# Two chained cross-attentions: a first body rearranged on all engines, one-column matmuls for layer 2's column dots, and a moved output tile at the end

## The edit

In the first body the DMA order, the order of work on PE, ACT, DVE and POOL, and the PSUM banks are changed: the key weight of layer 1 comes ahead of its query weight, wqk products are made block by block between the transposes, the spread of u0 moves behind the first projection, one block of scores comes ahead of the spread of the row terms, and the dots of layer 2 are divided among other work. The column dots of layer 2 (three 128x512 dots on DVE, with a transposed spread of betaq) become 12 one-column matmuls between the Wo products of wvo block 1, on the query bias laid down one element per partition. In the last but one body the front's last two tiles (pr 2, pr 3) come ahead of the back's weighing; in the last body late 3 lies between the two transposes of the probabilities.

```diff
-PREP0 = tiles("wqT0", 4) + tiles("wkT0", 2) + tiles("wqk0", 2) + tiles("u0", 1)
-PREP1A = tiles("wqT1", 4) + tiles("wkT1", 2)
-PREP1B = tiles("wvT1", 2) + tiles("wqk1", 2) + tiles("q1", 1)
-PREP1C = [("u1", 0), ("wvo", 0), ("wvo", 1), ("bo1", 0)]
-
-PREP_BANKS = (7, 0, 1, 2, 3, 4, 5, 6, 7) + (0, 1, 2, 3, 4, 5) + (6, 7, 2, 3, 6) + (3, 6, 7, 4)
+PREP0 = tiles("wqT0", 4) + tiles("wkT0", 2) + tiles("wqk0", 2)
+PREP1A = tiles("wqT1", 4) + tiles("wkT1", 2) + tiles("wvT1", 2)
+PREP1B = tiles("wqk1", 2)
+PREP1C = [("wvo", 0), ("u1", 0), ("c1", 0), ("wvo", 1), ("bo1", 0)]
+
+PREP_BANKS = (7, 0, 1, 2, 3, 4, 5, 6) + (0, 1, 2, 3, 4, 5) + (2, 3, 6, 7) + (3, 1, 0, 5, 4)
...
-FIRST = insert_after(insert_after(insert_after(front_only(STEADY), ("y", 1), PREP1A + tiles("rb", 1)), ("s0", 1), PREP1B),
-                     ("pr", 3), PREP1C)
+FIRST = insert_after(front_only(STEADY), ("y", 1), tiles("u0", 1) + PREP1A)
+FIRST = insert_after(FIRST, ("s0", 0), tiles("rb", 1))
+FIRST = insert_after(FIRST, ("s0", 1), PREP1B)
+FIRST = insert_after(FIRST, ("pr", 3), PREP1C)
...
-LAST = insert_after(LAST, ("s1", 1), [("late", 3)])
+LAST = insert_after(LAST, ("pt", 0), [("late", 3)])
...
+            for c in range(KC):
+                sp.dma_start(wk0_sb[:, c, :], wk0[c * P:(c + 1) * P, :]).then_inc(wk0_loaded[c], 16)
             for k in range(KD):
                 sp.dma_start(wq0_sb[:, k, :], wq0[k * P:(k + 1) * P, :]).then_inc(wq0_loaded[k], 16)
-            sp.dma_start(wk0_sb[:], wk0.rearrange("(k p) e -> p k e", p=P)).then_inc(loaded["wk0"], 16)
...
+            with nc.allow_non_contiguous_dma("two vectors, one element per partition"):
+                for t, v in ((bq1_col, bq1), (bk1_col, bk1)):
+                    sp.dma_start(t[:], by_partition(v)).then_inc(bq1_loaded, 16)
...
+            def weight_product(it, L, wqT, wkT, k):
+
+                g, h = divmod(k, 2)
+                dst = begin(it, f"wqk{L}", g) if h == 0 else at((f"wqk{L}", g))
+                for e in range(KD):
+                    mm = pe.matmul(dst[:, h * C:(h + 1) * C], wqT[:, e, k * P:(k + 1) * P], wkT[:, e, :],
+                                   start=e == 0, stop=e == KD - 1)
+                if h == 1:
+                    end(mm, f"wqk{L}", g)
...
+                def wq_block(k):
+                    pe.wait_ge(wq0_loaded[k], 16)
+                    transposes(it, "wqT0", k, [wq0_sb[:, k, e * P:(e + 1) * P] for e in range(KD)])
+
+                def product_of_block(k):
+                    wait_emptied(pe, it, "wqT0", k)
+                    weight_product(it, 0, wqT0, wkT0, k)
+
                 pe.wait_ge(ident_ready, 2)
-                for k in range(KD):
-                    pe.wait_ge(wq0_loaded[k], 16)
+                for c in range(KC):
+                    pe.wait_ge(wk0_loaded[c], 16)
                     for e in range(KD):
-                        mm = pe.transpose(at(("wqT0", e))[:, k * P:(k + 1) * P], wq0_sb[:, k, e * P:(e + 1) * P],
-                                          ident[:])
-                        if k == KD - 1:
-                            end(mm, "wqT0", e)
-                transpose_kv(it, "wkT0", wk0_sb, loaded["wk0"])
-                weight_products(it, 0, wqT0, wkT0)
+                        g, h = divmod(e, 2)
+                        mm = pe.transpose(at(("wkT0", g))[:, (h * KC + c) * P:(h * KC + c + 1) * P],
+                                          wk0_sb[:, c, e * P:(e + 1) * P], ident[:])
+                        if c == KC - 1 and h == 1:
+                            end(mm, "wkT0", g)
+                warm_up(BANK["wqk0", 1], 2)
+                wq_block(0)
+                wq_block(1)
+                for g in range(2):
+                    wait_emptied(pe, it, "wkT0", g)
+                product_of_block(0)
+                wq_block(2)
+                product_of_block(1)
+                wq_block(3)
+                product_of_block(2)
+                product_of_block(3)
+
+            def spread_u0(it):
                 pe.wait_ge(u_ready, 1)
                 spread(it, "u0", terms[0])
...
+            def column_products1(it):
+
+                pe.wait_ge(bq1_complete, 1)
+                dst = begin(it, "c1")
+                weights = [wkT1[:, e, c * P:(c + 1) * P] for c in range(KC) for e in range(KD)]
+                weights += [bk1_col[:, e:e + 1].to_broadcast([P, P]) for e in range(KD)]
+                for n, w in enumerate(weights):
+                    c, e = divmod(n, KD)
+                    mm = pe.matmul(dst[:, c:c + 1], w, betaq[:, e:e + 1], start=e == 0, stop=e == KD - 1)
+                    if n < len(weights) - 1:
+                        yield
+                end(mm, "c1")
+                yield
+
             def prepare1c(it):
-
-                pe.wait_ge(u_ready, 2)
-                spread(it, "u1", terms[1])
                 for g in range(2):
                     wait_emptied(pe, it, "wvT1", g)
                 pe.wait_ge(loaded["wo1"], 16)
-                for c in range(KC):
-                    dst = begin(it, "wvo", c)
-                    end(product(dst[:], [(wvT1[:, h, c * P:(c + 1) * P], wo1_sb[:, h, :])
-                                         for h in range(KD)]), "wvo", c)
+                dst = begin(it, "wvo", 0)
+                end(product(dst[:], [(wvT1[:, h, 0:P], wo1_sb[:, h, :]) for h in range(KD)]), "wvo", 0)
+                pe.wait_ge(u_ready, 2)
+                spread(it, "u1", terms[1])
+                dst = begin(it, "wvo", 1)
+                small = None
+                for h in range(KD):
+                    mm = pe.matmul(dst[:], wvT1[:, h, P:2 * P], wo1_sb[:, h, :], start=h == 0, stop=h == KD - 1)
+                    if h == KD - 1:
+                        end(mm, "wvo", 1)
+                    small = small or column_products1(it)
+                    for _ in range(KC + 1):
+                        next(small)
                 pe.wait_ge(bvwo_ready, KD + 2)
...
+                    spread_u0(it)
                     prepare1a(it)
                 if it.back:
                     transpose_n(it)
                 if it.last:
                     apply(it, "late", 1, "pc", PC, WVO)
                 if begin_it:
+                    scores0(it, (0,))
                     spread_first_r0(it)
-                if it.front:
+                    scores0(it, (1,))
+                elif it.front:
                     scores0(it)
                 if begin_it:
                     prepare1b(it)
                     weigh0(it, 1)
                 if it.back:
                     scores1(it)
-                if it.last:
-                    apply(it, "late", 3, "pc", PC, WVO)
                 if it.front:
                     if begin_it:
                         pe.wait_ge(wv0_ready, 1)
                     apply(it, "pr", 1, "wc", WC, WV0)
                 if it.back:
                     transpose_probs(it, 0)
+                    if it.last:
+                        apply(it, "late", 3, "pc", PC, WVO)
                     transpose_probs(it, 1)
+                if it.before_last:
+                    apply(it, "pr", 2, "wc", WC, WV0)
+                    apply(it, "pr", 3, "wc", WC, WV0)
                 for b in range(2):
-                    if it.front:
+                    if it.front and not it.before_last:
                         apply(it, "pr", 2 + b, "wc", WC, WV0)
                     if it.back:
                         wait_emptied(pe, it, "pt", b)
                         apply(it, "out", j, "pc", PC, WVO)
...
                     act.activation(bvwo[:, h, :], wo1_sb[:, h, :], ACT.Copy,
                                    scale=bv1_col[:, h:h + 1]).then_inc(bvwo_ready, 1)
 
             def finish_first(it):
 
-                for b in range(2):
-                    round_bank(it, "wc", b, halves(WC[0], b))
+                prepare1b(it, (0, 1))
+                round_bank(it, "wc", 0, halves(WC[0], 0))
+                prepare1b(it, (2, 3))
+                round_bank(it, "wc", 1, halves(WC[0], 1))
                 for j in range(J):
                     bias_of_rows(it, j)
+                bv_wo(it, range(KD))
+                beta_terms(it, range(KD))
+                round_bank(it, "wvo", 0, WVO[0][:, 0, :])
+                copy_bank(it, "u1", 0, u_b[1][:])
                 next_row_terms0(it)
-                copy_bank(it, "u1", 0, u_b[1][:])
-                bv_wo(it)
-                round_bank(it, "wvo", 0, WVO[0][:, 0, :])
+                round_bank(it, "wvo", 1, WVO[0][:, 1, :])
                 row_terms(it, (0, 1), 0)
-                round_bank(it, "wvo", 1, WVO[0][:, 1, :])
...
                     add(0)
                     statistics(0)
+                    if not it.back:
+                        row_terms1(it, (2,))
                     add(1)
                 if it.back:
                     cut_pt(0)
+                    if it.last:
+                        output(it, 3, "late", before_last)
```

(155 more changed lines are left out.)

60 lines of the change are left out of this document (27 added, 33 removed).

## What the kernel has to compute

```python
# layer 1 (emb = x, latent = ctx)
q = emb @ Wq + bq ; k = latent @ Wk + bk ; v = latent @ Wv + bv
w = softmax(q @ k.T / sqrt(512), axis=queries)
x = w @ v + emb
x = (x - mean(x)) * rsqrt(var(x) + 1e-6) * gamma + beta
# layer 2 (query = x, key = ctx)
Q = x @ Wq + bq ; K = ctx @ Wk + bk ; V = ctx @ Wv + bv
out = x + softmax(Q @ K.T * 512**-0.5) @ V @ Wo + bo
```

## The kernel as it stood

| | before |
|---|---|
| time, median of 3 runs | 683.93 us (682.66 to 687.15) |
| the profiled execution | 682.88 us, its span 680.8 us |
| PE busy | 667.1 us (98%) |
| DVE busy | 520.4 us (76%) |
| ACT busy | 424.6 us (62%) |
| POOL busy | 490.3 us (72%) |
| PE idle before its work in the first 70 us | 7.1 us in 7 waits |
| PE idle before its work in the last 81 us | 3.2 us in 4 waits |
| granted TensorE clock, mean | 0.997 of full |

### One profiled run, no edit

One profiled execution on the slowest core, in us unless ns is written; L12 is line 12 of the kernel. 1 busy time (PEld: TensorE's weight loads), 2 busy tenths in 40 slices (PEclk: granted clock), 3 DMA queues, 4 the chain that ended last, 5 costly groups with the idle time before them and its releaser, 6 DMA issues.

```text
span 680.8 us, 12411 instructions
## 1 busy us (share of the span) xinstructions
PE 667.1 (98%) x4047; PEld 589.4 (87%) x4047; DVE 520.4 (76%) x1227; ACT 424.6 (62%) x1037; POOL 490.3 (72%) x394
## 2 busy tenths in 40 slices
PE   8988999999999999999999999999999999999987
PEld 6975888989898898889889888988989898898976
DVE  4889687877868787786878778796877779687765
ACT  2765666576666747666575766656566665666542
POOL 0566968769596877959687795968778695866762
PEclk9998999999999999999999999999999999999999
DMA  9902005050220505032050503104040401302003
GB/s 296 317 6 77 32 2 171 1 170 0 73 96 0 169 0 170 0 94 76 0 169 0 170 0 121 48 10 159 0 170 0 142 28 40 129 0 78 1 1 124
DMA packets 34657, 53.47 MB, mean 79 GB/s; under 512 B 4560, under 2 KB 12752, under 8 KB 34640
## 3 DMA queue, kind: packets, MB, share of 16 engines
q1 hardware_dynamic: 34640, 53.26, 23.7%
HBM read 36.44 MB, written 16.81 MB: 78 GB/s over the span
## 4 chain that ended last, share of the span: by engine, by line
PE 89%; DVE 5%; POOL 2%; ACT 1%; DMA 1%; issue 1%; SPq 0%; DVEq 0%; POOLq 0%
PE bank L418 77%; PE bank L425 12%; DVE n L898 1%; DMA bk_b<-in_L_xattn_bk_dram 1%; POOL n L1215 1%; DVE stats L1054 1%; POOL wq_sb L1221 1%; DVE x_even L1049 0%; DVE rb L981 0%; DVE xT_lo L874 0%; DVE n L1065 0%; POOL rstd L1227 0%; ACT bank L747 0%; ACT n L715 0%; SPq L322 0%
## 5 line engine op out<-in xcount | busy, mean ns | idle before, releaser
L1234 POOL TENSOR_TENSOR prod<-n,u_b 128x512 f32<-128x512 f32 x64 | 81.5, 1297 | 44.7 <-DVE n L1065 39.3
L872 DVE SCALAR_TENSOR_TENSOR y_lo<-bank,terms,y_hi 128x512 fp32r<-128x512 f32 x64 | 48.0, 749 | 62.8 <-ACT y_hi L665 62.8
L1273 POOL TENSOR_TENSOR r<-r,beta_b 128x512 f32<-128x512 f32 x60 | 76.0, 1298 | 0.0
L1266 POOL TENSOR_TENSOR r<-n,gamma_b 128x512 f32<-128x512 f32 x60 | 75.7, 1299 | 0.0
L665 ACT ACTIVATE y_hi<-bank,terms 128x512 fp32r<-128x512 f32 x64 | 43.9, 686 | 39.9 <-PE bank L418 39.9
L1227 POOL TENSOR_TENSOR rstd<-var_eps,minus_half 128x2 f32<-128x2 f32 x32 | 22.4, 699 | 63.5 <-DVE var_eps L1061 63.4
L667 ACT ACTIVATE pc_hi<-bank 128x512 fp32r<-128x512 f32 x32 | 19.2, 598 | 68.2 <-PE bank L418 68.2
L1038 DVE SCALAR_TENSOR_TENSOR r<-bank,rinv,r 128x512 f32<-128x512 f32 x60 | 44.8, 747 | 11.2 <-PE bank L418 11.2
L418 PE MATMUL bank<-wv_hi,wc_hi 128*128 128x512 f32 x128 | 51.6, 403 | 1.8 <-issue 1.8
L747 ACT ACTIVATE bank<-e,neg 128x256 f32<-128x256 f32 x64 | 29.9, 468 | 35.1 <-DVE neg L1000 35.1
L418 PE MATMUL bank<-xT_hi,wqk_hi 128*128 128x512 f32 x128 | 51.2, 400 | 0.0
(11 more groups left out here) (201 smaller groups left out, 2355.0 us busy)
## 6 DMA issues: line engine op xcount, KB each, us to landing
out_dram<-r SPq DMA_DIRECT2D x15, 1024.0 KB, 5.4
x_even<-in_x_dram SPq DMA_DIRECT2D x8, 1024.0 KB, 7.2
ctxn<-in_ctx_dram SPq DMA_DIRECT2D x16, 512.0 KB, 3.7
x_odd<-in_x_dram SPq DMA_DIRECT2D x8, 1024.0 KB, 7.0
rb<-r_rows SPq DMA_DIRECT2D x15, 256.0 KB, 3.8
wq_sb<-in_L_xattn_Wq_dram SPq DMA_DIRECT2D x4, 256.0 KB, 3.4
wk_sb<-in_L_xattn_Wk_dram SPq DMA_DIRECT2D x2, 512.0 KB, 6.8
wv_sb<-in_L_xattn_Wv_dram SPq DMA_DIRECT2D x2, 512.0 KB, 9.2
```

Of the source, the lines that this page charges most:

```text
L872: i = dve.scalar_tensor_tensor(dst, src, bias, high.bitcast(F32), ALU.add, ALU.subtract)
L1234: pool.tensor_tensor(prod[j % 2][:], N[:, j, :], u_b[1][:], ALU.mult).then_inc(prod_ready, 1)
L1266: pool.tensor_tensor(r[:, j, :], N[:, j, :], gamma_b[:], ALU.mult).then_inc(scaled_ready, 1)
L1273: pool.tensor_tensor(r[:, j, :], r[:, j, :], beta_b[:], ALU.add).then_inc(resid_ready, 1)
```

## Measured

New time over old: 0.9969, so close to no change.

The changed kernel took 681.77 us (median of 20 runs, 679.90 to 683.28), the kernel before 683.97 us (median of 20, 682.66 to 687.15). The ratio is 0.9969, with a 95% interval of 0.9960 to 0.9977: faster by 0.3%, 2.2 us, where 7.7 us were forecast. The profiled execution has a span of 679.4 us (before: 680.8).

A forecast was written before the change was run, and what follows sets the result against it. The prediction took PE to bound the kernel nearly everywhere. Gains of 7.8 us less 2 us for a new wait, about 6, plus 1.7 us at the end made 7.7 us: 676.2 us expected, range 673.0 to 681.5 us.

The forecast's parts named there:

- Earlier start of the wqk products: First body: wqk products start on PE while the last weight block is still arriving, estimated to gain 2 us.
- The wait of 1.80 us for the wc lows: First body: splitting the dots on DVE should remove PE's wait of 1.80 us for the wc lows.
- The wait of 2.82 us for the sums: First body, ahead of the bias matmul: queuing the bvwo sums earlier on POOL should remove PE's 2.82 us wait.
- 1.2 us of low rate: First body, bias matmul: two instructions took 2.07 us; the 1.2 us lost to a low rate should go.
- The one-column matmuls: First body: 12 one-column matmuls add an estimated 1 us on PE.
- the missing spread and a faster start of the next transposes: First body on PE: together expected to give back about the 1 us that the one-column matmuls add.
- A new wait behind the row products: Next pair's first transposes: ScalarE needs two POOL row products, now behind sums and second rstd, before rounding; 2 us taken off.
- The tail, 1.7 us: End of the kernel: the 2.0 us wait for normalised rows should mostly go, as PE weighs first; 1.7 us gained.

## Afterwards

### Why the prediction was wrong

**The main cause of the small gain.** The two bvwo sums on POOL were moved from behind the second rstd and the row products to ahead of them. PE no longer waits 2.8 us for them at the bias matmul, but they now hold up the work that the second pair needs: they keep POOL for 3.76 us, and two normalise operations on DVE take 3.97 us beside them in place of 1.00, so that the statistics and the second rstd behind them come late. PE reaches the second pair's transposes 4.75 us earlier than before (58.33 against 63.08 us), then waits 2.50 us for the lows of xT and runs its first matmuls at half clock; by the transposes of n the lead is 1.17 us. With the sums cut to one column, and nothing else touched, the kernel took 677.18 us against 682.97 for the kernel before (ratio 0.9912; the change 0.9969): about 5.8 us of gain in place of 2.2, the transposes of n 4.12 us earlier, and no fall of the clock. With the sums moved further forward instead, ahead of the first rstd, and the row products ahead of the second, the wait only moved: PE stood 2.45 us for the row terms of layer 2, because the DVE dot ahead of them took 2.74 us beside a sum in place of 0.67, and the mean of ten executions was that of the kernel before (ratio 0.9994).

**Step by step.**

- Earlier start of the wqk products, estimated at 2 us: right in kind, 1.53 us (transposes of x at 15.46 against 16.99 us).
- The wait of 1.80 us for the wc lows goes: right. At the first product with wv the lead has grown to 3.82 us. The rest of it is the spread of betaq that is gone (0.35 us from its start to the next matmul) and a wait of 0.25 us ahead of the first scores.
- The wait of 2.82 us for the sums and 1.2 us of low rate go: the waits did, but the gain didn't come. From 3.82 us the lead grew only to 4.28 us at bo1 and 4.75 us at the next transposes. The one-column matmuls took the room: 24 instructions stretch the four products of wvo block 1 from 3.5 us (half of 7.03) to 6.03 us (50.90 to 56.93), 0.1 us each. The prediction priced them at 1 us, to be paid for by the missing spread and a faster start of the next transposes; they measured 2.5, and these two gave 0.35 and 0.3 us. Yet leaving out nine of the twelve gave nothing (ratio 0.9968 against the kernel before, as with all twelve), since PE then waited for DVE and POOL instead.
- A new wait behind the row products, priced at 2 us: right in place and in kind, but mis-sized. It cost 3.58 us of the lead: the wait of 2.50 us and 1.38 us of clock (6.97 against 5.59 us before, from the start of the projection to the transposes of n), less 0.30 us that the kernel before lost on slower transposes. With ten matmuls of no use laid into the wait, 2.75 us of them, the projection started 0.27 us later, the clock stayed full, and the kernel took 680.50 us against 681.77 with the change alone. Two things were left out of the price. The sums slow DVE, and so push back the second rstd on which the row products now wait; the kernel before showed this already, two normalise operations of 3.95 us beside the same sums at 57.49 us. And PE's clock fell behind the wait in the trace, a cost that the prediction had even read from the bias matmul of the kernel before, 2.07 us behind a wait of 2.82.
- The tail, 1.7 us: of the wait of 2.0 us for the normalised rows 1.8 went, but the lead grew only by 0.9 us (1.17 to 2.07), and 0.64 us of the rest is a wait for the lows of pc, one tile earlier, that was not there before. The move of the output tile late 3 between the two transposes of the probabilities lost 0.75 us again, which the prediction did not name; with it put back, the stretch from the last transposes of n to the last matmul was as before (25.33 and 25.34 us; 26.09 with the change). It came from a wait for the exponentials 0.46 us longer, which late 3 had filled, and one 0.29 us longer ahead of the weighing, whose bank late 3 had taken.

The step that failed is the sum of the terms: what was taken away from waits was added up as a gain of the whole, and what the moves cost was priced too low. Ahead of the second pair 7.8 us were counted, and 4.75 arrived, above all because the one-column matmuls took 2.5 us in place of 1. The new wait was to take off 2 us and took 3.58. The tail was to give 1.7 us and gave 0.9 less 0.75. In all that is 1.3 us, the difference of the two profiled spans (680.8 and 679.4 us) within 0.1. Besides, 7.8 less 2 is 5.8, which the prediction rounded up to 6; that is 0.2 us of its 7.7.

The medians differ by 2.2 us, 0.9 more than these traces account for. The traced execution of the kernel before (682.88 us) lies 1.1 us under its median. Of fifteen later executions of that kernel, seven had a mean granted clock of 0.997 and took 682.09 to 683.99 us, eight had 0.995 and took 683.94 to 684.72. None of the eight was traced, so where they lose more clock stays open.

The Trainium skill, SBUF — State Buffer, section "SBUF: two separate sides", says that VectorE and GpSimd share one pair of SBUF ports as an exclusive lock, taken for a whole instruction by whichever starts first, by VectorE for operations with two SBUF inputs or in a two-port mode. The runs agree: with the sums moved further forward, a dot on DVE with two inputs in SBUF that had begun 0.16 us behind a sum of 2.35 us took 2.74 us in place of 0.67.

### What to carry to other kernels

When work is moved ahead in one engine's queue, price what stands behind it in that queue, and what the moved operation does to the other engine beside it: here a POOL operation of 2.35 us cost a DVE operation beside it 2.07 us. A wait that is removed is gained only as far as the next wait lets it through; follow the lead from one fixed point of the program to the next rather than adding up waits. A kept tile that is moved to a later gap opens the gap that it filled before, and must lie in a bank that is not the next to be filled.

### What the runs showed of the hardware

The fall of TensorE's clock after a wait is not the same in every execution. Two traces, of the change and of the change with the output tile late 3 put back, have the same first body and the same wait of 2.50 us at the same place in it; in one the clock was then granted at 0.50, that is 1.2 in place of 2.4 GHz, for some 3 us (projection 6.97 us), in the other it stayed at 1.00 (5.60 us). With late 3 put back, four executions had a mean clock of 1.000 and four of 0.997, and the two groups lie 1.6 us apart (middles 679.55 and 681.19 us). With the change as it is, four of 20 had 0.999 or more (679.90 to 681.16 us) and sixteen 0.997 (681.30 to 683.28). The Trainium skill, TensorE: Matmul & The Clock Gate, "Part 1: The HAM clock gate", says of a kernel's start that the number of slow matmuls varies from run to run of one kernel. The two traces show the like behind a wait in the middle of a kernel.

A one-column matmul in fp32 costs PE far more than its column: each is two instructions in the trace, and the 24 took 0.1 us each between large products of 512 columns at 0.44 us an instruction; the profile shows 0.19 us of weight load for each of both kinds.
